# A decoder on eight cores: normaliser of the gated attention folded into its group norm, its turned weights copied in two halves, five fillers fewer

### Which function is being tuned?

```python
def _parallel_stabilized(qh, kh, vh, ig, fg):      # 4 heads of 32 features
    log_fg = jax.nn.log_sigmoid(fg)
    cs = jnp.cumsum(log_fg, axis=2)
    log_D = where(ltr, cs - cs^T, -inf) + ig^T
    max_log_D = jnp.max(log_D, axis=-1, keepdims=True)
    D = jnp.exp(log_D - max_log_D)
    C = einsum('bhsd,bhtd->bhst', qh, kh) / sqrt(DH) * D
    normalizer = maximum(abs(sum(C, axis=-1)), exp(-max_log_D))
    return einsum('bhst,bhtd->bhsd', C / (normalizer + 1e-6), vh)
h = _parallel_stabilized(...)
mean, var = h.mean(-1), h.var(-1)                  # over the 32 features of a head
h_norm = (h - mean) * rsqrt(var + 1e-05) * outnorm_scale
x = x + h_norm
```

### Which lines change?

- The constants FILL_BACK and FILL_LF go from 3 to 0 and from 4 to 2 fillers.
- The turns of cc go to two PSUM banks, two heads each; ScalarE copies the first half of ct, VectorE the second, and TensorE waits for both.
- The reciprocal of the normaliser nd and the product of h2 with it are gone. The statistics, the variance and the centring are taken from the raw products in PSUM, and the variance gets 1e-5 times nd squared added in place of 1e-5.

```diff
--- before.py
+++ after.py
@@ -36,7 +36,7 @@
 FILL_V0, FILL_V, FILL_LN = 5, 8, 7
 FILL_FOLD = 2
 FILL_S = [0, 0, 2, 2]
-FILL_BACK, FILL_CTX, FILL_QF, FILL_LF, FILL_DD, FILL_CT, FILL_GN = 3, 5, 1, 4, 9, 1, 5
+FILL_BACK, FILL_CTX, FILL_QF, FILL_LF, FILL_DD, FILL_CT, FILL_GN = 0, 5, 1, 2, 9, 1, 5
 FILL_XMS, FILL_LN3, FILL_XNF, FILL_UU, FILL_XS = 2, 7, 1, 1, 2
 
 
@@ -161,7 +161,7 @@
             "g_abs", "g_exp", "g_ln", "lf", "cs", "gg", "mm", "cm", "en"))
         sg, nd, rn, gv, gr = (sb(n, [128, NH2]) for n in ("sg", "nd", "rn", "gv", "gr"))
         dd, cc, ct = sb("dd", [128, NH2, S]), sb("cc", [128, NH2, S]), sb("ct", [128, NH2, S])
-        h2, hc = sb("h2", [128, NH2, DH2]), sb("hc", [128, NH2, DH2])
+        hc = sb("hc", [128, NH2, DH2])
         gn_stats, gn_mv = sb("gn_stats", [128, NH2, 6]), sb("gn_mv", [128, NH2, 2])
 
         w3 = [sb(f"w3_{i}", [128, W3_COLS]) for i in range(SLOTS)]
@@ -355,10 +355,12 @@
             keep_clock(FILL_DD, 5)
             for h in range(NH2):
                 pe.wait_ge(sem("cc_ready"), h + 1)
-                t = pe.transpose(ps[5][:, S * h:S * h + S], cc[:, h, :], ident)
-            t.then_inc(sem("ct_ps"), 1)
+                t = pe.transpose(ps[(5, 3)[h // 2]][:, S * (h % 2):S * (h % 2) + S], cc[:, h, :], ident)
+                if h % 2:
+                    t.then_inc(sem("ct_ps"), 1)
             keep_clock(FILL_CT, 6)
             pe.wait_ge(sem("ct_sb"), 1)
+            pe.wait_ge(sem("ct_hi_sb"), 1)
             for h in range(NH2):
                 f = slice(DH2 * h, DH2 * h + DH2)
                 mm_ = pe.matmul(ps[4][:, f], ct[:, h, :], ctx_tok[:, f], start=True, stop=True)
@@ -563,7 +565,7 @@
             act.wait_ge(sem("cm_ready"), 1)
             act.activation(en[:, :], cm[:, :], ACT.Exp, scale=-1.0).then_inc(sem("en_sb"), 1)
             act.wait_ge(sem("ct_ps"), 1)
-            act.activation(ct[:, :, :], ps[5][:, :].rearrange("p (h t) -> p h t", h=NH2), ACT.Copy)\
+            act.activation(ct[:, 0:2, :], ps[5][:, 0:256].rearrange("p (h t) -> p h t", h=2), ACT.Copy)\
                 .then_inc(sem("ct_sb"), 1)
 
 
@@ -753,6 +755,7 @@
                     .then_inc(sem("cc_ready"), 1)
 
             dve.wait_ge(sem("cc_ready"), NH2)
+
             st.mark(dve.scalar_tensor_tensor(out=nd[:, :], in0=sg[:, :], scalar=-1.0, in1=sg[:, :], op0=ALU.mult,
                                              op1=ALU.max))
             st.settle()
@@ -760,22 +763,21 @@
             st.mark(dve.tensor_tensor(nd[:, :], nd[:, :], en[:, :], ALU.max))
             st.settle()
             st.mark(dve.tensor_scalar(nd[:, :], nd[:, :], EPS_NORM2, None, ALU.add))
-            st.settle()
-            st.mark(dve.reciprocal(rn[:, :], nd[:, :]))
-            st.settle()
+            dve.wait_ge(sem("ct_ps"), 2)
+            dve.tensor_copy(ct[:, 2:4, :], ps[3][:, 0:256].rearrange("p (h t) -> p h t", h=2)).then_inc(sem("ct_hi_sb"), 1)
+            st.settle()
+            st.mark(dve.scalar_tensor_tensor(out=rn[:, :], in0=nd[:, :], scalar=EPS_GN2, in1=nd[:, :], op0=ALU.mult,
+                                             op1=ALU.mult))
             dve.wait_ge(sem("h2_ps"), 1)
-            st.mark(dve.tensor_tensor(h2[:, :, :], ps[4][:, 0:D].rearrange("p (h e) -> p h e", h=NH2),
-                                      rn[:, :].unsqueeze(2).to_broadcast([128, NH2, DH2]), ALU.mult))
-            st.settle()
-
+            raw = ps[4][:, 0:D].rearrange("p (h e) -> p h e", h=NH2)
             for h in range(NH2):
-                st.mark(dve.bn_stats(gn_stats[:, h, :], h2[:, h, :]))
+                st.mark(dve.bn_stats(gn_stats[:, h, :], raw[:, h, :]))
             st.settle()
             for h in range(NH2):
                 st.mark(dve.bn_aggr(gn_mv[:, h, :], gn_stats[:, h, :]))
             st.settle()
-            dve.tensor_scalar(gv[:, :], gn_mv[:, :, 1], EPS_GN2, None, ALU.add).then_inc(sem("gn_v_ready"), 1)
-            st.mark(dve.tensor_tensor(hc[:, :, :], h2[:, :, :], gn_mv[:, :, 0:1].to_broadcast([128, NH2, DH2]), ALU.subtract))
+            dve.tensor_tensor(gv[:, :], gn_mv[:, :, 1], rn[:, :], ALU.add).then_inc(sem("gn_v_ready"), 1)
+            st.mark(dve.tensor_tensor(hc[:, :, :], raw, gn_mv[:, :, 0:1].to_broadcast([128, NH2, DH2]), ALU.subtract))
             dve.wait_ge(sem("gn_in"), 16)
             st.settle()
             st.mark(dve.tensor_tensor(hc[:, :, :], hc[:, :, :], gn_scale[:, :].rearrange("p (h e) -> p h e", h=NH2),
```

### Where does the old version spend its time?

How to read it: one execution, slowest core, us unless ns; L and a number is a source line. 1 busy time by engine, 2 the same in 40 slices (tenths; PEclk the granted TensorE clock), 3 DMA queues, 4 the chain that set the end, 5 groups by cost and what they waited for, 6 DMA issues and landing times.

```text
span 309.9 us, 4692 instructions; the slowest of 8 cores (309.0 to 309.9 us)
## 1 busy us (share of the span) xinstructions
PE 265.0 (86%) x1664; PEld 170.1 (55%) x1664; DVE 174.8 (56%) x514; ACT 176.3 (57%) x447; POOL 97.6 (31%) x149
## 2 busy tenths in 40 slices
PE   2998887988879888697999799979988998899886
PEld 1565454655657544244754575566456645754574
DVE  2434535345353335697369737873886388449743
ACT  1242432556757541259556946794588558756862
POOL 1010120101201010395029404920591079008800
PEclk9999999999999999999999999999999999999999
DMA  6999960041252000000041005000600060000000
GB/s 152 297 333 312 307 244 2 1 134 26 112 164 109 1 2 0 0 3 0 1 148 61 0 2 190 16 2 0 207 3 0 0 208 0 0 2 0 2 2 8
DMA packets 4633, 23.65 MB, mean 76 GB/s; under 512 B 897, under 2 KB 1793, under 8 KB 3073
## 3 DMA queue, kind: packets, MB, share of 16 engines
q1 hardware_dynamic: 4610, 23.36, 23.5%
HBM read 23.29 MB, written 0.07 MB: 75 GB/s over the span
## 4 chain that ended last, share of the span: by engine, by line
PE 37%; POOL 19%; DVE 18%; ACT 15%; issue 8%; DMA 1%; SPq 0%; POOLq 0%; DVEq 0%; ACTq 0%
PE ps L240 7%; PE ps L443 6%; POOL inv L936 6%; POOL wf L957 5%; PE ps L299 3%; ACT cc L603 3%; ACT dd L603 3%; PE ps L304 2%; PE ps L407 2%; POOL wf L961 2%; PE ps L234 2%; POOL ln_r L905 2%; ACT L645 2%; POOL inv L946 2%; PE ps L248 2%
## 5 line engine op out<-in xcount | busy, mean ns | idle before, releaser
L240 PE MATMUL ps<-ident_h 128*128 128x512 bf16 x247 | 67.6, 390 | 2.9 <-ACT cc L603 2.2
L905 POOL TENSOR_TENSOR ln_r<-mv,minus_half 128x1 f32<-128x1 f32 x25 | 13.6, 543 | 157.1 <-DVE mv L664 157.1
L936 POOL TENSOR_TENSOR inv<-ss,minus_half 128x4 f32<-128x4 f32 x42 | 42.1, 1018 | 1.0
L240 PEld LDWEIGHTS ps<-ident_h 128*128 128x128 bf16 x247 | 22.1, 102 | 24.2 <-ACT cc L603 3.6
L443 PE MATMUL ps<-pt,w 128*128 128x128 f32 x192 | 25.2, 279 | 0.0
L398 PE MATMUL ps<-wvo,xs 128*128 128x512 f32 x48 | 23.6, 593 | 0.0
L443 PEld LDWEIGHTS ps<-pt,w 128*128 128x128 f32 x192 | 23.2, 191 | 0.3
L818 DVE TENSOR_TENSOR wf<-ps,tabs 128x512 f32<-128x512 f32 x36 | 23.0, 682 | 0.0
L388 PE MATMUL ps<-w,xs 128*128 128x512 f32 x36 | 19.6, 627 | 2.0 <-DVE wf L807 2.0
L699 DVE TENSOR_TENSOR yy<-act,ps 128x128 f32<-128x128 f32 x16 | 4.6, 288 | 28.9 <-ACT act L541 21.2
L840 DVE TENSOR_REDUCE mx<-ps 128x2 f32<-128x256 f32 x48 | 18.0, 418 | 4.9 <-PE ps L429 4.1
(11 more groups left out here) (187 smaller groups left out, 561.4 us busy)
## 6 DMA issues: line engine op xcount, KB each, us to landing
w<-in_w_dram SPq DMA_DIRECT2D x6, 1557.0 KB, 8.1
wf<-in_wf_dram SPq DMA_DIRECT2D x6, 1024.0 KB, 5.2
w<-in_w_dram SPq DMA_DIRECT2D x7, 768.0 KB, 14.0
w<-in_w_dram SPq DMA_DIRECT2D x1, 576.0 KB, 5.3
qks<-in_qk_scale_dram SPq DMA_DIRECT2D x1, 384.0 KB, 19.7
cst<-in_consts_dram SPq DMA_DIRECT2D x1, 320.0 KB, 6.6
w<-in_w_dram SPq DMA_DIRECT2D x1, 192.0 KB, 4.5
tok<-in_x_dram SPq DMA_DIRECT2D x1, 64.0 KB, 1.8
```

Source lines behind the costliest of these rows:

```text
L240: pe.matmul(ps[bank][:, :].rearrange("p (h t) -> p h t", h=4), ident_h[:, :], ident_h[:, :].unsqueeze(1).to_broadcast([128, 4, 128]), star ...
L905: pool.tensor_tensor(ln_r[:, :], mv[:, 1:2], minus_half[:, :], ALU.pow).then_inc(sem("ln_rstd"), 1)
L936: pool.tensor_tensor(inv3[t][:, h], ss3[t][:, h], minus_half[:, :].to_broadcast([128, 4]), ALU.pow)\
```

### How fast was the old version?

| | |
|---|---|
| time, median of 3 | 311.34 us (311.30 to 312.11) |
| the profiled execution: own time / span of slowest core | 311.74 us / 309.9 us |
| spans of the eight cores | 309.0 to 309.9 us |
| granted TensorE clock of the cores | 0.994 to 1.0 |
| busy: PE, DVE, ACT, POOL | 265.0, 174.8, 176.3, 97.6 us |
| fillers (L240) in all | 247, 67.6 us |
| chain that ended last: PE, POOL, DVE, ACT, issue | 37, 19, 18, 15, 8% |

### Did it help?

About level: a run takes 0.33% more time than it did.

The changed kernel takes 312.75 us (median of 20; 311.35 to 325.55) against 311.43 us before (median of 20; 311.10 to 326.68). The ratio is 1.0033, interval 1.0025 to 1.0041: slower by 1.0 us (1.3 us between the two medians), where 1.07 us less was forecast. Ratios and core tables leave out executions in which a whole die was disturbed, in both kernels.

A forecast was written before the change was run, and what follows sets the result against it. The second stage was taken as one chain through TensorE, VectorE, ScalarE and GpSimd, where a piece counts only where it ends last; 0.29 + 0.43 + 0.05 + 0.30 = 1.07 us, from 311.34 to 310.3 us, range 309.7 to 311.4.

The forecast's parts named there:

- the term for these three fillers: Second stage, ahead of the turn of xf: without fillers VectorE's wait before tok falls from 0.71 to 0.42 us, gain 0.29 us.
- the strongest way to slower: Second stage: clock falls to 1.2 GHz for want of five fillers, some 4 us of matmuls double, 314.3 us; slower 0.11.
- The further step: Stages behind the second start from its chain and were expected to keep its lead of 1.07 us.
- Two fillers ahead of lf: Second stage: four fillers hold the chain 0.86 us; two go, the two that stay end after lf is ready, gain 0.43 us.
- Two copies of the turned weights: ScalarE and VectorE copy 256 columns each, 0.42 us, ending near 121.95 instead of 122.01, gain 0.05 us.
- Group norm on the raw products: Product with rn drops out, 0.30 us, and its handover, about 0.03; statistics reading PSUM take off 0.03; gain 0.30 us.

### Why was the prediction wrong?

The prediction summed four gains to 1.07 us and expected 310.3 us; the kernel went to 312.75 us, 1.0 us slower than before by the ratio. The main cause is the three fillers taken away ahead of the turn of xf. Taken away alone from the kernel before they cost 2.04 us (313.27 for 311.23 us); put back into the changed kernel they bring it to 310.73 us, a ratio of 0.9981. Without them most cores fall to the half level of the clock at 111 to 112 us: six of eight in the profiled execution, none of eight before. A core that falls there spends 1.31 us more between the turn of xf and the product of q_feat with the gates (4.24 for 2.93 us), and one fallen core of eight is enough for the time.

- The step that failed is the term for these three fillers. They were priced at the wait that they caused, a gain of 0.29 us, and what they did for the clock was put at nothing in the sum. The fall was named as the strongest way to slower, with a chance of 0.11, from a clock of 0.994 to 1.0 before; but that reading was taken with the fillers in place and said nothing of the clock without them. Measured with these three alone taken away, the term is a loss of 2.04 us. The further step, that the stages behind would keep the lead of the second stage, held on the cores that kept their clock: their median span is 308.0 us, against 308.8 us in the kernel before.
- The time forecast for that fall was too long (314.3 us against 312.75): it charged 4 us for matmuls at half speed. The fall takes only part of the stage: a core with a mean clock of 0.994 takes 1.3 us longer than one that keeps it (median spans 309.3 and 308.0 us), a core at 0.989 2.8 us (310.8). In the profile of the kernel before without its three fillers, core means of 0.994 and 0.989 went with a half level that lasted from 111.7 to 115.1 us and from 112.8 to 119.7 us. On a core that fell, 1.06 of the 1.31 us lost were in five other fillers ahead of the turn of xn, which took 2.15 us for 1.09.
- Three fillers ahead of the turn of xf, forecast 0.29 us: VectorE's wait went from 0.71 to 0.48 us, 0.23 us.
- Two fillers ahead of lf, forecast 0.43 us: 0.33 us in the chain. With two gone, the weight load of lf waits for lf and ends behind the last filler, where it was hidden before. Taken away alone these two gave 311.01 for 311.23 us, at the edge of the noise, and no fall between 111 and 120 us.
- Two copies of the turned weights, forecast 0.05 us: nothing; the matmul starts 2.00 us after the first cc in both kernels. The estimate of 0.42 us for a copy of 256 columns was met. The sum let that copy begin at 121.53 us although it also said that it must wait for nd until 121.59 us, but in the trace it does begin 0.09 us before nd has ended (119.78 and 119.87 us), and the copying ends 0.09 us earlier than before. What was left out is the handover: 0.14 us from VectorE's copy to the matmul, against 0.05 us from ScalarE's.
- Group norm on the raw products, forecast 0.30 us: 0.41 us. The product with its handover was 0.33 us (123.25 to 123.58 us in the chain before), and from the start of the matmul to VectorE's first step it is 1.09 us in place of 1.19 us; the steps from there to GpSimd take 1.18 us in place of 1.16 us. Together with the copies, and all fillers in place, it gave 310.92 for 311.23 us.
- The sum was close, in part by luck, as the copies gave less than forecast and the group norm more: 0.23 + 0.33 + 0 + 0.41 = 0.97 us on a core that keeps its clock, for 1.07. With the three fillers moved to idle time ahead of the turn of xn, where they hold the clock and are nearly off the chain, the changed kernel took 310.28 us for 311.36, ratio 0.9968 (0.9955 to 0.9980). The miss of the time is the clock.
- The profiled execution showed only part of the loss: at 311.46 us it was among the shortest. Of the 18 executions, 14 had a slowest core at 0.989 or less, and the profiled one had no core there.

Of the clock the Trainium skill says that "the default state is throttled, and activity releases the throttle" ("TensorE: Matmul & The Clock Gate", "Part 1: The HAM clock gate"). The runs agree in so far as three bf16 matmuls of about 0.25 us each decided it: without them the clock fell from 1.00 to 0.50 on most cores, and with them, in their old place or moved, it stayed at 1.00. Busy time alone did not decide it: with one of the three, TensorE was busy for 1.17 us from 109 to 111 us, where the kernel before had 1.19 us, and five of eight cores fell. The same part of the Trainium skill says that what the chip watches is not aligned to the start of a kernel, so that the same kernel sees the change of clock at different points from run to run. That would fit six of eight cores falling here while core 0, with as little work, did not; no run here set that alignment, so why some cores are spared stays open.

### What carries over to other kernels?

A filler is not worth its length: before one is removed, ask what holds the clock without it, and try it alone, as the busy time of TensorE around it does not settle the question. Look at the clock of every core in several executions, since the slowest of eight needs one fall. A filler that holds the clock can often move a step earlier into time that waits for another engine; it then holds it just as well and leaves the chain. Split a copy between two engines only if the second is free when its half is ready, and count the handover from it to the reader (here 0.14 us from VectorE, 0.05 us from ScalarE).

### What did the runs show of the hardware?

- No single wait was long: the two waits of TensorE ahead of the fall were about 0.6 us each (109.3 to 109.94 and 110.27 to 110.87 us on core 3), with one turn between them. The fall came at about 111.5 us, when TensorE was working again.
- Busy time and waits did not tell a stretch that holds the clock from one that does not: busy for 1.17 us of 2 with waits of 0.62 and 0.18 us, five of eight cores fell; busy for 1.19 us with waits of 0.62 and 0.19 us, none did. The first had one bf16 filler ahead of the turn of xf, the second three.
- The half level lasted twice as long on some cores as on others, in one execution of one program: with only the three fillers taken from the kernel before, from 111.7 to 115.1 us on core 5 (mean clock 0.994) and from 112.8 to 119.7 us on core 3 (0.989). In that execution the three cores with the long stretch fell later (112.3 to 112.8 us) than the two with the short one (both 111.7 us). What decides this was not tried.
- The price of a fall depends on what runs in it. Between 111 and 115 us it was 1.31 us; at 122 us, where the chain lies mostly on VectorE and GpSimd, about 0.3 us (a matmul of 1.42 for 1.09 us), which the kernel before pays on some cores too (0.994 on one core of its profiled execution).
